# Batch 0's first pass in other PSUM banks and another order, and the last output grown inside its second pass: a cross-attention kernel on one Trainium2 core

## The edit

- **Wq's last four fills.** Fills 12 and 15 go to `mm[1]`, 13 and 14 to the `pv` banks; 12 is made at step 0 ahead of the q matmuls, 13 and 14 at step 1, 15 at step 2.
- **Wout's fills** go through `pv[1]`, `mm[0]` and `mm[1]` in turn, and start at step 3: one a step to step 12, two from step 13 on. `pv[0]` is left to the turned logarithms.
- **Batch 1's q** is left out of batch 0's first pass. 48 of its 192 matmuls stand ahead of the second pass (before, 96 were done by there), 18 in each of the first seven groups, and the rest behind. As `mm` holds Wout fills, its first tile waits for all 16 Wout splits.
- **DVE in batch 0's first pass.** Centring is in steps 4 and 5, normalising in steps 6 and 7.
- **POOL.** The first two k splits of batch 1 stand ahead of the last `q_stack` fill, the other two behind it, and the z splits after them all. SP's transposes follow that order: keys first, then z.
- **Small instructions.** In `lse_half` and `lse_rows` the TENSOR_TENSOR, CAST and TENSOR_SCALAR forms become SCALAR_TENSOR_TENSOR with two inputs, in all batches; the third unit in `L_UNITS` is 1.
- **The last batch.** 6 output matmuls a step in its first pass, residual adds at steps 5, 9 and 13. Its own output takes 6 matmuls behind each of groups 3 to 7 of the second pass, first and second tile side by side, and 66 behind it; the third and fourth tile lie in the score banks.

```diff
-        WO_STEPS = {n: (n - 4,) for n in range(4, 12)} | {n: (2 * n - 16, 2 * n - 15) for n in range(12, 16)}
+        WQ_STEPS = {0: (12,), 1: (13, 14), 2: (15,)}
+        WO_STEPS = {n: (n - 3,) for n in range(3, 13)} | {n: (2 * n - 16, 2 * n - 15) for n in range(13, 16)}
+        Q0_STEPS = {0: (0, 24), 1: (24, 48), 3: (48, 72), 4: (72, 96)}
         Q0_SPLITS = {2: 2, 5: 3}
-        WQ_STEPS = {0: (12,), 1: (13,), 2: (14, 15)}
...
+            if f in (12, 15):
+                return mm[1][:].rearrange("p (c s) -> p c s", c=2)
+            return pv[(f + (f > 12)) % 2][:]
+        def wo_bank(f):
+            return pv[1][:] if f % 3 == 0 else mm[f % 3 - 1][:].rearrange("p (c s) -> p c s", c=2)
+        def o_bank(c, i):
+            if known(c, B - 1) and i >= 2:
+                return score[0][:, 2 * i - 4:2 * i - 2].rearrange("p j s -> p (j s)")
+            return mm[i % 2][:]
...
             load_w(KT + 3)
-            turn_z(1)
             load_w(KT + 4)
-            load_w(KT + 5)
-            load_x(2)
             turn_k(1, 1, 0)
             turn_k(1, 1, 1)
+            load_w(KT + 5)
             load_w(KT + 6)
             turn_k(1, 1, 2)
+            turn_k(1, 1, 3)
             load_w(KT + 7)
-            turn_k(1, 1, 3)
+            turn_z(1)
+            load_x(2)
...
             fill_q0_tile(2, range(J))
+            for c in range(2):
+                k_split(1, 1, c)
+            fill_q0_tile(3, range(J))
+            for c in range(2, 4):
+                k_split(1, 1, c)
             for st in range(ST):
                 z_split(1, st)
-            fill_q0_tile(3, range(J))
-            for c in range(4):
-                k_split(1, 1, c)
...
-                if f < 2:
-                    pe.wait_ge(wq_lo, W_FILLS - 1 + f)
+                if f == 0:
+                    pe.wait_ge(wq_lo, 15)
+                elif f < 3:
+                    pe.wait_ge(q_lo, f + 2)
                 else:
-                    pe.wait_ge(wo_lo, f - 1)
-                if f == min(WO_STEPS[L_STEP + 1]):
-                    pe.wait_ge(l_done, 2)
+                    pe.wait_ge(wo_lo, f - 2)
...
                     elif v == 0 and not known(a, 0):
-                        pe.wait_ge(q_lo, (a - 1) * FILLS + i + 3)
+                        pe.wait_ge(wo_lo, W_FILLS)
...
+            O_GROW = [(i, k) for k in range(KT) for i in (0, 1)] + [(i, k) for i in (2, 3) for k in range(KT)]
...
-            O_AT_LAST = [5 * n for n in range(STEPS + 1)] + [O_ALL] * (G + 2)
-            Q_AT_STEP_FIRST = [0] * 12 + [0, 16, 32, 48, 64]
-            Q_AT_FIRST = [96 + 12 * g for g in range(G)] + [186, Q_ALL]
+            O_AT_LAST = [6 * n for n in range(STEPS + 1)]
+            Q_AT_FIRST = [48 + 18 * g for g in range(G)] + [182, Q_ALL]
...
                     if g >= 1:
                         probs_times_v(b, pb, g - 1)
+                    if last and g >= 3:
+                        o_last(6 * (g - 3), 6 * (g - 2))
...
-                dve.tensor_tensor(lse_t[:, :, h], nmax[:, :, h], ln_s[:, :, h], ALU.subtract).then_inc(lse_step, 1)
+                dve.scalar_tensor_tensor(out=lse_t[:, :, h], in0=nmax[:, :, h], scalar=1.0, in1=ln_s[:, :, h], op0=ALU.mult, op1=ALU.subtract).then_inc(lse_step, 1)
...
-                dve.tensor_copy(l_rows[:, 1, :], l_rest[:]).then_inc(l_done, 1)
+                dve.scalar_tensor_tensor(out=l_rows[:, 1, :], in0=l_rest[:], scalar=1.0, in1=l_rest[:], op0=ALU.mult, op1=ALU.max).then_inc(l_done, 1)
...
-                    if first and 1 <= n < 5:
-                        if n < 3:
-                            centre(1, n - 1)
-                        else:
-                            normalise(1, n - 3)
                     if first and n in Q0_SPLITS:
                         q_split(0, Q0_SPLITS[n])
+                    if first and n in (4, 5):
+                        centre(1, n - 4)
+                    if first and n in (6, 7):
+                        normalise(1, n - 6)
...
-            O_ADDS, O_ADDS_LAST = (6, 8, 11, 14), (8, 10, 15)
+            O_ADDS, O_ADDS_LAST = (6, 8, 11, 14), (5, 9, 13)
```

68 lines of the change are left out of this document (41 added, 27 removed).

## The computation

```python
def reference(x, ctx, mask, Wq, Wout, gamma, beta):      # x, ctx: (8, 256, 1024)
    z = (x - mean(x)) * rsqrt(var(x) + 1e-5) * gamma + beta
    Q, K, V = split_heads(z @ Wq.T), split_heads(ctx), split_heads(ctx)   # 32 heads of 32
    scores = einsum('bhsd,bhtd->bhst', Q, K) * 32 ** -0.5                  # masked keys: -inf
    attn = einsum('bhst,bhtd->bhsd', softmax(scores), V)
    return x + merge_heads(attn) @ Wout.T
```

## The kernel as it stood

| | us |
|---|---|
| median of 3 runs | 625.65 (624.72 to 625.89) |
| the profiled execution, its own time | 625.53 |
| its span in the trace | 623.7 |
| PE busy | 565.2 (91%) |
| ACT, DVE, POOL busy | 427.9, 377.7, 187.2 |

### One profiled run, no edit

One profiled execution on the slowest core, in us unless ns is written; L12 is line 12 of the kernel. 1 busy time (PEld: TensorE's weight loads), 2 busy tenths in 40 slices (PEclk: granted clock), 3 DMA queues, 4 the chain that ended last, 5 costly groups with the idle time before them and its releaser, 6 DMA issues.

```text
span 623.7 us, 12079 instructions
## 1 busy us (share of the span) xinstructions
PE 565.2 (91%) x4529; PEld 372.0 (60%) x4529; DVE 377.7 (61%) x771; ACT 427.9 (69%) x1317; POOL 187.2 (30%) x244
## 2 busy tenths in 40 slices
PE   3886646999999999999999999999999999998897
PEld 2765334865577546765677557755776567744443
DVE  7767954476866466646845686647674672178211
ACT  2345834568966787659966886679766996699740
POOL 1807910028302560059004720265005800030000
PEclk9988557899999999999999999999999999999999
DMA  8949980038943598129912894359523972121202
GB/s 319 265 137 256 240 169 0 6 85 158 241 78 96 93 208 181 63 50 219 232 54 68 153 238 88 98 117 224 139 71 81 197 165 66 39 52 68 72 1 102
DMA packets 122522, 80.90 MB, mean 130 GB/s; under 512 B 101984, under 2 KB 103360, under 8 KB 122464
## 3 DMA queue, kind: packets, MB, share of 16 engines
q1 hardware_dynamic: 118816, 73.64, 49.7%
q0 software_dynamic: 3648, 6.50, 5.8%
HBM read 34.61 MB, written 8.39 MB: 69 GB/s over the span
## 4 chain that ended last, share of the span: by engine, by line
PE 69%; DVE 11%; ACT 8%; SPq 5%; DMA 4%; issue 3%; POOL 2%; DVEq 0%
PE mm L455 25%; PE mm L480 17%; PE pv L541 10%; PE score L529 9%; PE score L505 6%; ACT score L652 6%; DVE nmax L814 3%; SPq L199 3%; DMA ctx_sb<-in_ctx 1%; DMA beta_b<-in_L_xattn_ln_beta 1%; PE pv L420 1%; DVE wqT L737 1%; DVE lse_t L821 1%; DMA q_stack<-l_rows 1%; ACT probs L674 1%
## 5 line engine op out<-in xcount | busy, mean ns | idle before, releaser
L652 ACT ACTIVATE score<-score,nmax 128x256 f32<-128x256 f32 x512 | 229.9, 465 | 51.5 <-DVE nmax L814 50.6
L814 DVE TENSOR_REDUCE nmax<-score 128x2 f32<-128x512 f32 x256 | 164.2, 685 | 71.2 <-PE score L505 70.8
L455 PE MATMUL mm<-zT,wqT 128*128 128x256 f16 x1536 | 190.6, 281 | 5.1 <-DVE wqT L737 5.1
L480 PE MATMUL mm<-woT,aT 128*128 128x512 f16 x768 | 183.6, 379 | 4.1 <-DVE o_buf L858 4.1
L674 ACT ACTIVATE probs<-score 128x1024 f32<-128x1024 f32 x128 | 124.0, 1022 | 78.6 <-PE score L529 78.3
L455 PEld LDWEIGHTS mm<-zT,wqT 128*128 128x128 f16 x1536 | 153.7, 101 | 30.6 <-issue 4.9
L480 PEld LDWEIGHTS mm<-woT,aT 128*128 128x128 f16 x768 | 74.6, 97 | 76.6 <-DVE o_buf L858 7.1
L652 ACT ACTIVATION_READ_ACCUMULATOR score<-score,nmax 128x1 f32 x512 | 114.3, 223 | 0.0
L335 POOL CAST z_nat<-x_nat 128x1024 f16<-128x1024 f32 x14 | 14.5, 1037 | 252.0 <-DVE x_nat L805 252.0
L505 PE MATMUL score<-k_stack,q_stack 97*128 97x256 f16 x512 | 79.8, 279 | 10.6 <-ACT score L652 6.6
L851 DVE TENSOR_TENSOR aT<-pv,aT 128x256 f16<-128x256 f32 x64 | 26.9, 424 | 90.4 <-ACT aT L682 89.5
(11 more groups left out here) (73 smaller groups left out, 349.6 us busy)
## 6 DMA issues: line engine op xcount, KB each, us to landing
ctx_sb<-in_ctx SPq DMA_DIRECT2D x8, 1024.0 KB, 5.8
res<-in_x SPq DMA_DIRECT2D x32, 256.0 KB, 3.3
out<-o_buf SPq DMA_DIRECT2D x32, 256.0 KB, 2.7
x_nat<-in_x SPq DMA_DIRECT2D x7, 1024.0 KB, 6.1
...
```

What stands on the lines that cost most here:

```text
L455: last = pe.matmul(mm[i % 2][:, m2 * S:(m2 + 1) * S], wqT[:, wp, k, m * P:(m + 1) * P], zT[:, zp, k, :], start=(v2 == 0), stop=(v2 == KT * ...
L480: last = pe.matmul(mm[i % 2][:], aT[:, ap, k, st * P:(st + 1) * P], woT[:, wp, k, nh * 512:(nh + 1) * 512], start=(v == 0), stop=(v == O_M ...
L652: last = act.activation(score[n % 2][:, j, :], score[n % 2][:, j, :], ACT.Exp, bias=nmax[:, st, h, j, gl:gl + 1], accum_out=sums[:, st, h, ...
L814: dve.tensor_reduce(nmax[:, st, h, at, gl], score[n % 2][:, at, :], AX.X, ALU.max, negate=True).then_inc(max_done, 1)
```

## Forecast, written ahead of the run

PE was taken to bound most of the kernel, with holes in batch 0's first pass and the last batch's second pass. 9.1 - 5.25 - 1.0 + 2.2 + 1.2 = 6.25 us less than 625.53: 619.3 us, range 611.5 to 623.5.

## On the chip

Change in run time: -1.1%.

| | before | after |
|---|---|---|
| median, us | 625.77 (624.72 to 626.76, 4 runs) | 617.2 (614.25 to 623.3, 4 runs) |
| the profiled execution, us | 625.53 | 616.8 |
| its span, us | 623.7 | 615.0 |
| PE, DVE, ACT busy, us | 565.2, 377.7, 427.9 | 558.7, 378.9, 427.5 |

The ratio is 0.9888, with an interval of 0.985 to 0.9926: about 1.1% faster. Measured again it was 0.9879 (0.9852 to 0.9906). The prediction was 619.3 us, range 611.5 to 623.5.

A forecast was written before the change was run, and what follows sets the result against it.

The forecast's parts named there:

- Batch 0's first pass: With the q matmuls gone, batch 0's second pass starts at 107.9 instead of 117.06; gain 9.1 us.
- the walk: The prediction's step-by-step timing of batch 0's first pass: step 11's max at 85.3, second pass at 107.9.
- The walk through the hold: Batch 0, steps 5 to 10: DVE instructions wait for POOL's at the shared port; this stretch loses 4.9 us.
- the second normalise loses to POOL: Batch 0's first pass: the normalise waits to 76.8, so step 11's max starts at 85.3; the dearer branch, taken.
- an instruction held for 5 to 8 us: Expected in the profile after: a DVE x_nat or lse_t instruction of 5 to 8 us, ending with a POOL instruction.
- one of 3 to 4 us near 62: Expected in batch 0's first pass in the profile after: a DVE instruction of 3 to 4 us near 62.
- The rival that had the form free of the hold: Batch 0's first pass: new form not held for long, step 11 at 77.9 to 79.5; 612 to 614 us, chance 0.17.
- Second pass of batch 0: 144 of the next q's matmuls lie in or behind it, before 96; loss 5.25 us.
- The l_rows forms: First pass of batches 1, 4, 5 and 6: two-input forms cost 0.26 us per call; loss 1.0 us.
- The last batch: Earlier third residual add starts its second pass sooner, gain 2.2 us; output matmuls fill PE's idle time there, gain 1.2 us.
- Rival 3: Batch 0: SyncE's queue turns the hold into a late z, second pass starts at 116; 627.3 us, chance 0.10.

The follow-up runs named there:

- the probes: Two runs of the whole changed kernel with a section behind its last store, where DVE instructions meet back-to-back POOL instructions; no time given.
- the first probe: Changed kernel plus 36 stretches behind its last store: nine DVE instruction forms, each started free and at three points of a POOL k-split row; no time given.

## Looking back

### Why the prediction was right, point by point

- **Batch 0's first pass, 9.1 predicted, 11.6 and 9.6 measured** in the two profiles (69.0 and 71.0 us from step 0 to the second pass), and 10.9 and 10.7 where the probes ran the same kernel. The walk had 14.1 us won behind step 11's max and 4.9 lost ahead of it; measured were 13.4 and, from step 0 on, 1.7. Of the 13.4, 7.7 are the q matmuls by the run with q alone left out, so the mechanism named is the larger part and not all of it. Step 11's max started at 83.36, with step 0 itself 1.3 us late, so 3.2 us earlier than the 85.3 of the walk allows. From there to the last split the sum stands: 16.2 predicted, 16.5 measured. I kept 6.35 for the 48 matmuls, and 7.0 for a longer low clock was the better figure: 6.91 and 8.18 (7.04 and 8.22 in the probes).
- **The walk through the hold was wrong in its rule.** The second centre was to wait until 64.6 through a whole row; it was let in behind one COPY and ended at 64.30, 0.4 us later than free. The forecast took the branch in which the second normalise loses to POOL (85.3); it won (69.10, 1.27 us). In that branch the four small instructions were to be through at 84.0, and were by 83.44. Both holds come from one fact that I lacked: a row that follows a wait lets DVE in, a row that follows POOL's DMA issues doesn't. The second centre met the first kind, lse_t the second, and before it was the same. That 85.3 came so near is luck: the centre's hold was 2.3 us too long, and the context, which the walk had landing at 59.3, landed at 61.6, 2.3 us the other way. In the execution where it did land at 59.4 (the one with all old forms) step 11's max started at 80.13, 44.1 us behind step 0 and not the walk's 49.1. Of the signs named, two didn't come: an instruction held for 5 to 8 us (4.09), and one of 3 to 4 us near 62 (1.65). The rival that had the form free of the hold (612 to 614) was wrong too: the form doesn't matter, as both probes and the runs with old forms show.
- **The rule from the Trainium skill** ("SBUF — State Buffer", Who interferes with whom), that the second one waits until the first is finished, agrees with the 1.08 us behind POOL and with the starts of the first probe, where DVE waited 0.20 to 0.84 us, each time for the one instruction in hand. It says nothing of a row of POOL instructions, and that is where 6.58, 4.09 and 6.90 us come from.
- **Second pass of batch 0**: +5.25 predicted, +5.2 measured; 18 matmuls at 1.97 us each group are 0.109 each.
- **The l_rows forms**: 0.26 us per batch was right (67.10 against 66.85, and 0.41 for each of the three instructions), but it lies in all six batches: 1.5 us, where I had four and 1.0. Against it, two batches that took 68.09 and 67.39 us before, behind a DMA, took 67.10 like the rest. Net -0.3 instead of +1.0. That is in part luck: the wait for this DMA comes and goes. In batch 3 it was 0.16 us when the change was run again, and 1.28 and 1.15 us in the two variants with a wait on POOL (that batch took 68.3 and 68.2 us); what sets it wasn't tried.
- **The last batch**: 3.4 predicted, 3.3 measured in this profile, and in both parts. ACT's first exponential of the last second pass stands 32.7 us behind step 0, before 35.1: 2.4 against 2.2 predicted; the rest, 0.9 against 1.2. In the second profile the first part is the same and the second is -0.4 us, because the clock fell for a while: the 1.2 is won only where it stays up. The rows of after, with PE full from group to group and 66 matmuls behind:

```profile
591.62 1.40 PE mm L498 x6
593.02 0.88 PE score L568 x8
593.90 1.00 PE pv L580 x16
594.90 1.40 PE mm L498 x6
596.31 1.07 PE pv L580 x16
597.38 3.99 PE mm L498 x18
601.38 10.37 PE score L498 x48
```

- **Rival 3** (late z transposes) didn't occur. They stood behind all keys with nothing in their way, and were issued by 90.95. The last of them, issued at 89.6, landed at most 5.7 us later, so by 95.3, over 4 us ahead of the matmuls that read z at 99.84; the walk had 4:

```profile
83.35 7.60 SPq L205 DMA_TRANSPOSE zT<-z_nat  x4
```

The profiled execution's 616.8 lies 2.5 us under 619.3: 2.5 us more in the first pass, 1.3 in batches 1 to 6, and 1.3 the other way from a later step 0.
